# A DLRM recommendation tower: four pipeline steps from gather to pair products instead of seven, a drain in halves, and the flat matmul in four column groups without a copy ahead of it

### What is the reference?

```python
e = stack([tbl_f[ids[:, f]] for f in range(26)], axis=1)      # 2048 samples x 26 x 64
x = layer_norm(dense_t @ Wd.T)                                # 2048 x 128
y = layer_norm(einsum('bnd,ed->bne', e, Ws))                  # 2048 x 26 x 128
y = layer_norm(einsum('bne,pn->bep', y, Wsi))                 # over p, 32 of them
T = concatenate([x[:, None, :], swapaxes(y, 1, 2)], axis=1)   # 33 vectors of 128
Z = einsum('bnd,bmd->bnm', T, T)
z = layer_norm(Z[:, TRIL_I, TRIL_J] @ Wl.T)                   # 528 -> 512, 384 kept
h = concatenate([z, dense_t], axis=1)
h = maximum(h @ W_top1 + b_top1, 0.0)
h = maximum(h @ W_top2 + b_top2, 0.0)
return h @ W_top3
```

### Which lines change?

The stages' lags become shorter: products start at step 4 where they started at 7, and their copy out is in the same step, `flat` is at 9 where it was at 13. The order of the stages within a step changes on TensorE and on ScalarE. `zr` and `z_rows` go; `zs` has two buffers, and `flat` reads it, as 28 matmuls with weights of 32 columns, four for each of the seven slots, each into its own 32 partitions of `bank_h`. The last pair of units goes through the top layers as two halves of 128 samples. Some of the first steps' set-up work is spread over more steps, in one bank.

```diff
-TURN_AT, GRAM_AT, SCALE_AT, MIX_AT, PROJ_AT, CHAIN_AT, PROD_AT, ZOUT_AT = 2, 3, 4, 4, 5, 6, 7, 8
-XCOL_AT, MOVE_AT, FLAT_AT, TURNZ_AT, GAINZ_AT = 6, 11, 13, 16, 17
-DENSEX_AT, TURNX_AT, SUMX_AT = 1, 2, 3
-TOP1_AT, TOP2_AT, TOP3_AT = (22, 23, 24), 28, 29
+TURN_AT, GRAM_AT, SCALE_AT, MIX_AT, PROJ_AT, CHAIN_AT, PROD_AT, ZOUT_AT = 1, 2, 2, 2, 3, 3, 4, 4
+XCOL_AT, SUMCOL_AT, MOVE_AT, FLAT_AT, TURNZ_AT, GAINZ_AT = 2, 3, 7, 9, 12, 13
+TOP1_AT, TOP2_AT, TOP3_AT = (18, 19, 20), 24, 25
 LAST = NSUP - 1
-OPEN_AT, CLOSE_AT = 8 * LAST + 17, 8 * LAST + 21
-STEPS = CLOSE_AT + 4
+TAIL = 8 * LAST + 8
+LAST1_AT, LAST2_AT, LAST3_AT = (TAIL + 5, TAIL + 9), (TAIL + 8, TAIL + 10), (TAIL + 9, TAIL + 11)
+RELU1_AT, RELU2_AT = (TAIL + 6, TAIL + 10), (TAIL + 9, TAIL + 11)
+STEPS = TAIL + 13
...
-        zs = sb("zs", [P, 4, SLOTS, 32])
-        zr = sb("zr", [P, SLOTS, P])
+        zs = sb("zs", [P, 2, 4, SLOTS, 32])
...
             def gram(u, k):
                 t0, t1 = GROUPS[k]
                 pe.wait_ge(embt_ok, 4 * u + k + 1)
-                after(pe, t_ok, 4 * u + k + GRAM_AT - CHAIN_AT + 1)
-                after(pe, scaled, 4 * u + k + GRAM_AT - SCALE_AT + 1)
+                after(pe, scaled, 4 * u + k)
...
             def flat(u, piece):
                 s0, s1 = PIECES[piece]
                 if piece == 0:
-                    pe.wait_ge(zr_ok, u + 1)
+                    pe.wait_ge(zs_in[u % 2], 8 * 16 * (u // 2 + 1))
                     after(pe, zt_ok, u)
                     if u == 0:
-                        pe.wait_ge(late_v, 5)
+                        pe.wait_ge(late_v, 7)
                 for s in range(s0, s1):
-                    mm = pe.matmul(bank_h[:, :], zr[:, s, :], wz[:, s, :],
-                                   start=(s == 0), stop=(s == SLOTS - 1))
+                    for j in range(4):
+                        mm = pe.matmul(bank_h[32 * j:32 * j + 32, :], zs[:, u % 2, j, s, :], wz[:, s, :],
+                                       start=(s == 0), stop=(s == SLOTS - 1))
                 if s1 == SLOTS:
                     mm.then_inc(flat_done, 1)
...
+            def last1(a):
+                cols = slice(UNIT * a, UNIT * a + UNIT)
+                pe.wait_ge(zt_ok, NU - 1 + a)
+                if a == 0:
+                    pe.wait_ge(scaled, 4 * NU)
                 for c in range(4):
+                    if a == 0:
+                        o, first = bank_g[:, UNIT * c:UNIT * c + UNIT], (3, 4)
+                    else:
+                        o, first = last_banks[c][:, 0:UNIT], ()
+                    for t in first + (0, 1, 2):
+                        rhs = zt[:, t, cols] if t < 3 else dense[:, LAST % DB, t - 3, cols]
+                        mm = pe.matmul(o, w1[:, t, P * c:P * c + P], rhs, start=(t == 3), stop=(t == 2))
+                    if a == 1:
+                        mm.then_inc(last_done, 1)
+                if a == 0:
+                    mm.then_inc(top1_done, 1)
...
             for s in range(STEPS):
                 u = unit(s, MOVE_AT)
                 if u is not None:
                     move_products(u)
-                i = top2_of(s)
+                i = sup(s, TOP2_AT)
                 if i is not None and i + DB < NSUP:
                     load_dense(i + DB)
             sp.wait_ge(stored, 16 * NSUP)
@@ -418,20 +434,51 @@

             def open_last():
                 pe.wait_ge(y_ok, 8 * NU)
-                pe.wait_ge(u_ok, 4 * NU)
-                pe.wait_ge(embt_ok, 4 * NU)
                 for c in range(4):
                     for t in (3, 4):
-                        pe.matmul(last_banks[c][:, 0:SUP], w1[:, t, P * c:P * c + P],
-                                  dense[:, LAST % DB, t - 3, :], start=(t == 3), stop=False)
-
-            def close_last():
-                pe.wait_ge(zt_ok, NU)
+                        pe.matmul(last_banks[c][:, 0:UNIT], w1[:, t, P * c:P * c + P],
+                                  dense[:, LAST % DB, t - 3, UNIT:2 * UNIT], start=(t == 3), stop=False)
+
+            def last1(a):
+                cols = slice(UNIT * a, UNIT * a + UNIT)
+                pe.wait_ge(zt_ok, NU - 1 + a)
+                if a == 0:
+                    pe.wait_ge(scaled, 4 * NU)
                 for c in range(4):
-                    for t in range(3):
-                        mm = pe.matmul(last_banks[c][:, 0:SUP], w1[:, t, P * c:P * c + P], zt[:, t, :],
-                                       start=False, stop=(t == 2))
-                    mm.then_inc(last_done, 1)
+                    if a == 0:
+                        o, first = bank_g[:, UNIT * c:UNIT * c + UNIT], (3, 4)
+                    else:
+                        o, first = last_banks[c][:, 0:UNIT], ()
+                    for t in first + (0, 1, 2):
+                        rhs = zt[:, t, cols] if t < 3 else dense[:, LAST % DB, t - 3, cols]
+                        mm = pe.matmul(o, w1[:, t, P * c:P * c + P], rhs, start=(t == 3), stop=(t == 2))
+                    if a == 1:
+                        mm.then_inc(last_done, 1)
+                if a == 0:
+                    mm.then_inc(top1_done, 1)
+
+            def last2(a):
+                cols = slice(UNIT * a, UNIT * a + UNIT)
+                pe.wait_ge(h1_ok, 2 * LAST + 1 + a)
+                if a == 0:
+                    pe.wait_ge(y_out, LAST)
+                else:
+                    pe.wait_ge(h2_ok, LAST + 1)
+                for c in range(2):
+                    for t in range(4):
+                        mm = pe.matmul(bank_m[:, UNIT * c:UNIT * c + UNIT], w2[:, t, P * c:P * c + P],
+                                       h1[:, t, cols], start=(t == 0), stop=(t == 3))
+                mm.then_inc(top2_done, 1)
+
+            def last3(a):
+                cols = slice(UNIT * a, UNIT * a + UNIT)
+                pe.wait_ge(h2_ok, LAST + 1 + a)
+                pe.wait_ge(t_ok, 4 * NU)
+                pe.wait_ge(zc_ok, 4 * NU)
+                for c in range(2):
+                    mm = pe.matmul(bank_z[0:1, cols], w3c[:, c:c + 1], h2[:, c, cols],
+                                   start=(c == 0), stop=(c == 1))
+                mm.then_inc(top3_done, 1)

             def top2(j):
                 pe.wait_ge(h1_ok, 2 * j + 2)
@@ -455,8 +502,6 @@
                 pe.wait_ge(dense_in[i % DB], 16 * (i // DB + 1))
                 after(pe, sx_ok, i)
                 after(pe, h1_ok, 2 * (i - 2))
-                if i == 1:
-                    pe.wait_ge(late_v, 5)
                 for a in range(2):
                     for c in range(2):
                         mm = pe.matmul(bank_m[:, E * a:E * a + E], dense[:, i % DB, c, P * a:P * a + P],
@@ -476,51 +521,60 @@

             def late(s):

+                if s == 4:
+                    pe.wait_ge(late_v, 2)
+                    pe.matmul(bank_h[:, :], sel[:, 0, :], part[:, :], start=True, stop=True).then_inc(late_p, 1)
+                if s == 5:
+                    pe.wait_ge(late_v, 4)
+                    pe.matmul(bank_h[:, :], sel[:, 1, :], part[:, :], start=True, stop=True).then_inc(late_p, 1)
                 if s == 6:
-                    pe.wait_ge(late_v, 2)
-                    pe.wait_ge(sx_ok, 1)
-                    pe.matmul(bank_h[:, :], sel[:, 0, :], part[:, :], start=True, stop=True)
-                    pe.matmul(bank_m[:, :], sel[:, 1, :], part[:, :], start=True, stop=True).then_inc(late_p, 1)
+                    pe.wait_ge(late_v, 5)
+                    pe.matmul(bank_h[:, :], sel[:, 2, :], part[:, :], start=True, stop=True).then_inc(late_p, 1)
                 if s == 7:
-                    pe.wait_ge(late_v, 4)
-                    pe.matmul(bank_h[:, :], sel[:, 2, :], part[:, :], start=True, stop=True)
-                    pe.matmul(bank_m[:, :], sel[:, 3, :], wx, start=True, stop=True).then_inc(late_p, 1)
+                    pe.wait_ge(late_v, 6)
+                    pe.matmul(bank_h[:, :], sel[:, 3, :], wx, start=True, stop=True).then_inc(late_p, 1)

             for s in range(STEPS):
+                c = chunk(s, PROJ_AT)
+                if c:
+                    project(*c)
+                c = chunk(s, GRAM_AT)
+                if c:
+                    gram(*c)
                 c = chunk(s, PROD_AT)
                 if c:
                     products(*c)
-                c = chunk(s, PROJ_AT)
-                if c:
-                    project(*c)
-                c = chunk(s, TURN_AT)
-                if c:
-                    turn(*c)
-                if s == OPEN_AT:
-                    top2(LAST - 1)
+                a = half_of(s, LAST1_AT)
+                if a is not None:
+                    last1(a)
+                if s == TAIL + 5:
                     open_last()
                 for piece in range(3):
+                    j = top1_of(s, piece)
+                    if j is not None:
+                        top1(j, piece)
                     u = unit(s, FLAT_AT + piece)
                     if u is not None:
```

(170 more changed lines are left out.)

### What does the profiler show before the change?

How to read it: one execution, slowest core, us unless ns; L and a number is a source line. 1 busy time by engine, 2 the same in 40 slices (tenths; PEclk the granted TensorE clock), 3 DMA queues, 4 the chain that set the end, 5 groups by cost and what they waited for, 6 DMA issues and landing times.

```text
span 976.4 us, 15555 instructions
## 1 busy us (share of the span) xinstructions
PE 738.1 (76%) x6347; PEld 473.0 (48%) x6347; DVE 439.5 (45%) x807; ACT 258.3 (26%) x629; POOL 394.6 (40%) x420
## 2 busy tenths in 40 slices
PE   1357757778678877877788878887877987779897
PEld 1335534444345553554545535554545655447564
DVE  3265544554444554255443545435444355336700
ACT  1022222232223223133222223213222133214422
POOL 6674444453444354253442445344343344330000
PEclk9776776777778787687778777777777778769998
DMA  8310010111010020111101120010101001010110
GB/s 279 115 24 17 19 37 17 33 21 32 18 36 14 16 50 16 29 20 24 34 18 28 19 47 17 18 31 18 40 18 29 19 17 35 15 35 1 21 19 1
DMA packets 28566, 31.65 MB, mean 32 GB/s; under 512 B 9928, under 2 KB 20944, under 8 KB 28112
## 3 DMA queue, kind: packets, MB, share of 16 engines
q0 software_dynamic: 13312, 13.66, 7.0%
q1 hardware_dynamic: 15168, 16.99, 6.8%
q10 hardware_dynamic: 16, 0.01, 0.0%
HBM read 23.28 MB, written 0.01 MB: 24 GB/s over the span
## 4 chain that ended last, share of the span: by engine, by line
PE 61%; issue 19%; another core or an unknown queue 8%; ACT 6%; DVE 5%; DMA 1%; SPq 0%; ACTq 0%
PE bank_y L369 13%; PE bank_h L391 12%; PE bank_z L379 9%; PE bank_m L414 8%; PE bank_u L358 7%; PE bank_t L334 5%; ACT zbig L578 2%; PE bank_m L442 1%; DVE ssum L831 1%; PE bank_g L344 1%; ACT zr L584 1%; PE bank_m L449 1%; PE bank_m L462 1%; ACT sq L566 1%
## 5 line engine op out<-in xcount | busy, mean ns | idle before, releaser
L262 POOL DMA_INDIRECT emb<-in_tables,ids x416 | 394.4, 948 | 480.4 <-PE bank_g L344 352.4
L379 PE MATMUL bank_z<-tt 128*32 128x34 f32 x4096 | 103.7, 211 | 138.0 <-issue 96.1
L561 ACT COPY us<-bank_u 128x512 f32<-128x512 f32 x64 | 37.5, 585 | 516.3 <-PE bank_u L358 443.9
L369 PE MATMUL bank_y<-us,proj 64*128 64x512 f32 x256 | 149.5, 928 | 15.2 <-issue 12.4
L379 PEld LDWEIGHTS bank_z<-tt 128*32 128x32 f32 x4096 | 73.9, 119 | 167.2 <-issue 165.2
L391 PE MATMUL bank_h<-wz,zr 128*128 128x512 f32 x224 | 135.4, 745 | 2.0 <-issue 1.2
L825 DVE TENSOR_TENSOR tt<-bank_y,biasc 128x512 f32<-128x512 f32 x128 | 81.7, 680 | 112.1 <-remote 88.3
L358 PE MATMUL bank_u<-mix_w,emb 128*128 128x192 f32 (+4 forms) x512 | 97.2, 328 | 30.3 <-DVE emb L814 18.8
L358 PEld LDWEIGHTS bank_u<-mix_w,emb 128*128 128x128 f32 x512 | 88.9, 211 | 51.1 <-issue 38.0
L831 DVE TENSOR_REDUCE ssum<-sq 128x32 f32<-128x1024 f32 x64 | 77.9, 1217 | 47.5 <-ACT sq L566 31.8
L795 DVE TENSOR_TENSOR prod<-bank_g,emb 128x512 f32<-128x512 f32 (+1 forms) x64 | 37.5, 586 | 135.8 <-PE bank_g L344 110.5
(11 more groups left out here) (107 smaller groups left out, 576.5 us busy)
## 6 DMA issues: line engine op xcount, KB each, us to landing
emb<-in_tables,ids POOLq DMA_INDIRECT x416
zs<-zbig SPq DMA_DIRECT2D x64, 70.0 KB
zs<-zbig SPq DMA_DIRECT2D x64, 42.0 KB
dense<-in_dense SPq DMA_DIRECT2D x8, 256.0 KB
wfull<-in_wfull SPq DMA_DIRECT2D x1, 2048.0 KB
wz<-in_wrows SPq DMA_DIRECT2D x1, 1792.0 KB
w<-in_w SPq DMA_DIRECT2D x1, 1280.0 KB
w<-in_w SPq DMA_DIRECT2D x1, 512.0 KB
```

Of the source, the lines that this page charges most:

```text
L262: pool.indirect_dma_start(emb[:, e, t, D * a:D * a + D], None, x_in["tables"], bass.IndirectOffsetOnAxis(ap=ids[:, col:col + 1], axis=0),) ...
L369: mm = pe.matmul(bank_y[a][:, :], proj[q, :], us[q, h % 2, :], start=True, stop=True)
L379: mm = pe.matmul(bank_z[PR * j:PR * j + PR, ZC * g:ZC * g + ZC], one[:, C0:ZC], one, start=True, stop=True)
```

### What were the times without the change?

| | |
|---|---|
| median of 3 runs | 978.95 us (978.67 to 982.82) |
| the profiled execution's own time | 978.19 us |
| its span in the trace | 976.4 us |
| PE busy, matmul records | 738.1 us (76%), 6347, and as many weight loads |
| DVE, ACT, POOL busy | 439.5, 258.3, 394.6 us |
| stretch 240 to 480 us | PE busy 188.23 us with 1660 matmul records, granted clock 0.77 |
| stretch 890 to 910 us | PE busy 18.96 us with 275 matmul records, granted clock 1.00, POOL idle |
| flat (L391), all 224 records | 135.4 us |
| products (L379), all 4096 records | 103.7 us busy, 138.0 us idle before them, 96.1 of it "issue" |
| ACT copy into us (L561), one | 0.585 us |
| first products in the trace | at 64.50 us |

### What happened to the run time?

Run time went up by 11.3%.

The changed kernel takes 1087.85 us (1081.97 to 1090.07, 10 runs) against 978.77 us of the kernel before beside it: a ratio of 1.1133, 95% interval 1.1087 to 1.1179, or 109 us.

The account below looks back on a forecast made before the run. The prediction took TensorE to bound the kernel, partly through issue idle before the products. Flat +16, zbig wait -30, project +20, fill about -15 and drain -8 were summed to -17: 962 us, range 925 to 1030.

Parts of the forecast that it names:

- The bound: TensorE bounds the kernel, not by arithmetic alone: busy 188 of 240 us, 68.2 us issue idle before the products.
- Flat in four column groups: In flat on TensorE, groups run side by side; 56 records take 8.1 us, plus 1 us a unit held up: +16.
- The zbig wait gone: The products' wait for the zbig copy, 25.1 us in 640, goes as the copy follows in the same step: -30.
- Project behind mix: Project follows mix with only a turn between while ScalarE copies for 0.58 us: +0.3 in 64 steps, +20.
- Shorter fill: At the kernel's start, where products wait until 64.5 us, the shorter fill gives about 15 us.
- Halves in the drain: At the end, halves take half of the last 3.7 us layer and about half of the one before: -8.
- The strongest way to slower: Instruction pace binds the middle: 97 us for added instructions, less 23 of fill and drain, 1053 us; slower overall 0.34.

### Why was the prediction wrong?

The prediction was 962 us, range 925 to 1030, and faster at 0.58. It measured 1087.85 us, a ratio of 1.1133 (1.1087 to 1.1179).

The main cause of the loss is when GpSimd's gathers run. TensorE's 64 product records of a chunk are the densest stretch of its program (0.76 us for all when nothing halts them), and in most steps in which gathers run beside them only the first 40 to 50 go at once and the rest come a few at a time, about every 0.72 us. In a part that the diff above leaves out, the change released each burst of six or eight gathers by mix instead of gram, and its new order put project and gram between mix and the products. So the burst began about 1.8 us ahead of the products, where most often it had begun 0.4 us behind their start. Issue idle before the products rose from 96.1 to 258.8 us. With that release alone moved behind the products, the changed kernel took 810.57 us, 0.8257 of the kernel before (0.8191 to 0.8323). With the early gathers alone put into the kernel before, by a release by mix and by project ahead of the products (the two were not tried apart), it took 1.1146 of its time (1.1064 to 1.1229), with 260.3 us of issue idle: the change's whole loss without its four steps and without its flat.

Point by point:

- **The bound.** "TensorE bounds the kernel, though not by its arithmetic alone" held, and so did the halts of about 0.7 us. The step that failed is the next one: the prediction took the halts as a fixed property of the products and put what the change does to them at nothing, with no term for how the gathers lie against the products. They grew by 162.7 us of issue idle. The timeline of the kernel before had the sign. Where the first gather of a burst began 0.4 us behind the start of the products, 47 records ran and then the halts came; where it began 0.6 us behind, all 64 ran at once.
- **Flat in four column groups: +16 us.** About right, a little dear. Alone in the kernel before it cost 1.0% (0.5 to 1.5%), 5 to 15 us. That the groups run side by side held too: 896 records in 142.9 us against 224 in 135.4. The Trainium skill says on the page "TensorEngine Tiling (Array Packing)", under Key Properties, that different tiles of the array can load weights and multiply in parallel; the trace agrees.
- **The zbig wait gone: -30 us.** It is gone from the list of waits, where it stood with 40.5 us in the whole trace of the kernel before, 10 more than was priced.
- **Project behind mix: +20 us.** The wait is there, 0.3 us a time and 17.8 us in the whole trace. This held.
- **Shorter fill: -15 us.** The first products are at 51.29 us instead of 64.50, 13 us sooner, and those of the eighth chunk still 11 us sooner (150.3 and 161.1). This held.
- **Halves in the drain: -8 us.** From the last flat to the end of the trace it is 12.8 us (1072.2 to 1085.0) where it was 21.2 (955.2 to 976.4), 8.4 less. This held.
- **The strongest way to slower: 1053 us by a price per instruction.** Its sum came 35 us short of the time, which was luck, as its mechanism was wrong. Flat cut into pieces of 128 columns, with as many added instructions, took 0.9983 of the kernel before (0.994 to 1.0027); and the changed kernel with flat put back as it was, and so with nearly all added instructions gone, still took 1.100 of it (1.0925 to 1.1075).

The shallower order has a cost of its own that the sum missed: with 78 gathers in place of 416 the changed kernel took 674.75 us and the kernel before 642.72, one execution each. TensorE was busy 16.5 us longer, and mix waited 36.3 us for the scaled rows against 14.0; gram, the variance and mix now share one step, while mix came a step behind gram in the kernel before.

Issue idle before the products is not the whole price of a badly placed gather. With the gathers released by gram, as in the kernel before, the changed kernel had only 28.7 us of it and took 938.35 us; released behind the products, it had 47.9 and took 810.57. In the slower of the two TensorE waited 98.9 us between 240 and 880 us for ScalarE's copy of mix's result, in the faster 30.4. Why that copy came late is open. The kernel before was not run with its gathers behind the products, so what the four steps are worth once the gathers lie well is open too.

Open is what a gather takes from TensorE. "Issue" means that no record shows it. The Trainium skill ("Runtime: NRT & Kernel Launch", Instruction fetch mechanics) says that instructions are brought in by DMA, in blocks of 256, and that this is mostly hidden. In the profiles one queue of kind instruction moved 51 packets before and 56 after:

```profile
q8 instruction: 51, 0.84, 0.4%
```

```profile
q8 instruction: 56, 0.92, 0.3%
```

The matmul and weight-load records are 12694 and 14158, near 250 a packet, which agrees if this queue is TensorE's. The halts, though, come every one to five records and not once in 256 instructions. If the gathers slow that supply, this trace would show it as issue idle; no run here separates it from another contention of gathers and TensorE's queue.

### What carries over to other kernels?

When an engine halts for "issue" in its densest stretch, look in the timeline for what another engine issues at that moment, gathers above all, and move that release before changing the stages. A semaphore that paces a gather is a scheduling decision: choose it so that the burst starts behind the dense stretch, and after any reorder see how long the burst's start lies ahead of or behind the dense stretch. A change that moves both the order and the release should be tried with each alone.

### What did the runs show of the hardware?

- The number of product records that run before the first halt goes with the lead of the gathers over the products: 25 where a burst of eight has run for 7.8 us, 41 at a lead of 1.8 us, 42 at 1.0, 47 when the gathers begin 0.4 us behind their start, and all 64 when they begin 0.6 us or more behind it. In the kernel before the last holds in 15 of 53 steps. Without gathers all 64 run in 0.76 us.
- Behind the halts TensorE's granted clock falls to its lower level, 1.2 GHz. In the changed kernel it was 0.74 of full speed in 7 us of halts, in which TensorE was busy for 2.85 us, and 0.51 in the 3.3 us behind them, in which `flat` ran without a gap:

```profile
607.00:614.00 7.00, 2.85 (x71) 1.71 (x73) 3.01 (x6) 1.06 (x1) 4.29 (x5) 0.74 0.15 27
614.00:617.30 3.30, 3.30 (x16) 0.52 (x10) 2.25 (x4) 1.44 (x7) 0.00 (x0) 0.51 0.24 44
```

- Between 240 and 480 us the granted clock was 0.77 in the kernel before, 0.80 in the changed one, 0.86 with the gathers at gram, 0.89 with them behind the products, and 1.00 in the kernel before with few gathers, where TensorE was busy 227.91 of 240 us. So shorter halts pay twice. With the gathers behind the products, the changed kernel's 7079 matmul records took 608.9 us busy instead of 751.6, of which the products are 84.8 and flat's 896 records 38.0 (164.0 to 126.0); TensorE's idle time fell by 131.8 us.
- Four times flat's matmul records for the same arithmetic cost 1% of the kernel's time in column groups and nothing measurable in pieces of 128 columns.
